# Two-layer sandwich transformer on eight cores: feed-forward inputs transposed by DMA through DRAM instead of by TensorE

## What was changed

For the second to eighth pass, the transposes on TensorE and their copies from PSUM are gone. SyncE stores each normalised tile (XS0) to a DRAM tensor `s_x` of 1024 x 1024 bf16, and after the last `up` matmul of a pass issues eight transposing DMAs, each of 128 columns, into XF0. Statistics and normalisation of all eight tiles now lie in the gate-up stretch, at units 4 and 5 of every six; before, two were there and six in the down stretch. The loads of their inputs move with them. TensorE waits for the transposing DMAs at the end of the down stretch. The first pass is as before.

```diff
@@ tensor_program, down(B)
-                    if B < 7 and j < 7:
-                        for jj in ((0, 1) if j == 0 else (j + 1,)):
-                            x_tile(xf_unit(B + 1, jj))
                 if B < 7:
-                    for jj in (6, 7):
-                        wait_free(pe, ("X", xf_unit(B + 1, jj)))
+                    pe.wait_ge(S["xf_tr"], 128 * (B + 1))
@@ vector_program, gate_up(B)
-                    if B < 7 and i in (42, 45):
-                        u = xf_unit(B + 1, (i - 42) // 3)
+                    if B < 7 and i % 6 == 4:
+                        u = xf_unit(B + 1, i // 6)
                         x_stats((u,))
                         normal([("x", u)], 1)
@@ vector_program, down(B)
-                    us = (xf_unit(B + 1, j + 2),) if B < 7 and j < 6 else ()
-                    if us:
-                        x_stats(us)
                     settle()
+                    if B < 7 and j == 3:
+                        dv.wait_ge(S["xst"], xf_unit(B + 1, 7) + 1)
...
-                    normal([("w", idx)] + [("x", u) for u in us])
+                    normal([("w", idx)])
@@ scalar_program
-                if u >= 2:
+                if 2 <= u < 42:
                     wait_fill(ac, ("X", u - 2))
+                elif u >= 42:
+                    ac.wait_ge(S["xs_st%d" % (u % 2)], 16 * ((u - 40) // 2))
...
-                    if B < 7 and i in (43, 46):
-                        normalise(xf_unit(B + 1, (i - 43) // 3))
+                    if B < 7 and i % 6 == 5:
+                        normalise(xf_unit(B + 1, i // 6))
...
-            def down(B):
-                for j in range(8):
-                    if B < 7 and j < 7:
-                        for jj in ((0, 1) if j == 0 else (j + 1,)):
-                            x_evac(xf_unit(B + 1, jj))
-                        if j < 6:
-                            normalise(xf_unit(B + 1, j + 2))
@@ sync_program
+            def x_store(B, j):
+                u = xf_unit(B, j)
+                if j == 0 and B > 1:
+                    sp.wait_ge(S["xf_tr"], 128 * (B - 1))
+                sp.wait_ge(S["xst"], u + 1)
+                sp.dma_start(out=rows(s_x, j), in_=A[:, XS0(u):XS0(u) + 1024]).then_inc(S["xs_st%d" % (u % 2)], 16)
@@ sync_program, gate_up(B)
-                    if hc == 19 and B < 7:
-                        for jj in range(3):
-                            xp_load(B + 1, jj)
+                    if hc % 3 == 0 and j and B < 7:
+                        x_store(B + 1, j - 1)
+                    if hc % 3 == 1 and j < 7 and B < 7:
+                        if j == 0:
+                            xp_load(B + 1, 0)
+                        xp_load(B + 1, j + 1)
@@ sync_program, down(B)
-                    if B < 7 and j + 3 < 8:
-                        xp_load(B + 1, j + 3)
+                    if B < 7 and j == 0:
+                        x_store(B + 1, 7)
+                        for i in range(2):
+                            sp.wait_ge(S["xs_st%d" % i], 64 * (B + 1))
+                        for cc in range(8):
+                            sp.dma_start(out=A[:, XF0 + cc * 1024:XF0 + (cc + 1) * 1024], in_=s_x[:, cc * 128:(cc + 1) * 128],
+                                         transpose=True).then_inc(S["xf_tr"], 16)
```

More of the change, by code:

```diff
@@ L70, in build_program @@
     tres = internal("tres", [64, 1024], F32)
+    s_x = internal("s_x", [1024, 1024], BF16)
     es = contextlib.ExitStack()
@@ L185, in build_program @@
             + ["cx_in%d" % i for i in range(2)] + ["xc_st%d" % i for i in range(2)]
-            + ["l1w_in%d" % i for i in range(5)]
+            + ["l1w_in%d" % i for i in range(5)] + ["xs_st0", "xs_st1", "xf_tr"]
         )
@@ L911, in attention @@
                         queries(n // 4 + 1, range(8))
[L913 to L917, removed]
             def gate_up(B):
@@ L1039, in scalar_program @@
                 gate_up(B)
-                down(B)
         def gpsimd_program(po):
```

## What the kernel has to compute

```python
x = x + _layernorm(_L0_attn_ref(_layernorm(x), Wq, Wk, Wv))          # causal attention, one head
x = x + _layernorm(_L0_ffn_ref(_layernorm(x), w_gate, w_up, w_down)) # feed-forward, hidden 3072
x = x + _layernorm(_L1_attn_ref(_layernorm(x), ...))                 # attends the last 32 tokens only
x = x + _layernorm(_L1_ffn_ref(_layernorm(x), w_gate, w_up, w_down))

def _L0_ffn_ref(x, w_gate, w_up, w_down):       # int32 weights times 1/127
    gate = jnp.einsum('bsd,hd->bsh', x, wg)
    up = jnp.einsum('bsd,hd->bsh', x, wu)
    h = jax.nn.silu(gate) * up
    return jnp.einsum('bsh,dh->bsd', h, wd)
```

## The kernel as it stood

| | before |
|---|---|
| median of 3 runs | 2854.83 us (2851.59 to 2917.1) |
| profiled execution, its own time | 2855.15 us |
| its span, slowest core | 2853.6 us (all cores 2838.8 to 2853.6) |
| TensorE busy with matmuls | 2643.5 us, 93% |
| VectorE / ScalarE / GpSimd busy | 43% / 25% / 18% |
| gate-up matmuls (L388) | 1356.0 us |
| down matmuls (L408) | 672.8 us |
| data moved by DMA | 354.78 MB, mean 124 GB/s |

### One profiled run, no edit

The page is one execution under the profiler, slowest core; times in us unless marked ns, Lnnn a source line. Parts: engine busy times, 40 slices in busy tenths (PEclk is TensorE's granted clock), DMA queues, the critical chain, the costliest instruction groups (busy, mean ns, idle before and its releaser), DMA issues.

```text
span 2853.6 us, 39725 instructions; the slowest of 8 cores (2838.8 to 2853.6 us)
## 1 busy us (share of the span) xinstructions
PE 2643.5 (93%) x13280; PEld 1229.9 (43%) x13280; DVE 1219.4 (43%) x3575; ACT 708.0 (25%) x942; POOL 504.4 (18%) x252
## 2 busy tenths in 40 slices
PE   4879967997999999999999998988999999999998
PEld 2434433443444444444444443443444444444443
DVE  3144434443135455545544554333554444253123
ACT  2333223322112222122212222443222212121110
POOL 0011111111001332233123310210133022010002
PEclk9989988998999999999999999999999999999999
DMA  9199799855532334234323436712333423332211
GB/s 193 29 161 195 113 158 182 159 134 141 133 133 104 111 123 157 99 132 150 124 96 133 155 119 203 141 52 77 142 113 119 148 104 106 126 114 71 81 67 74
DMA packets 95625, 354.78 MB, mean 124 GB/s; under 512 B 9888, under 2 KB 9888, under 8 KB 94336
## 3 DMA queue, kind: packets, MB, share of 16 engines
q1 hardware_dynamic: 84480, 297.71, 30.5%
q0 software_dynamic: 10944, 54.53, 15.2%
HBM read 339.35 MB, written 103.02 MB: 155 GB/s over the span
## 4 chain that ended last, share of the span: by engine, by line
PE 79%; DVE 7%; DMA 4%; issue 3%; ACT 2%; another core or an unknown queue 2%; SPq 1%; POOL 1%; DVEq 0%; ACTq 0%; POOLq 0%
PE PS L388 42%; PE PS L408 23%; PE PS L324 3%; PE PS L300 3%; PE PS L279 3%; PE PS L267 2%; DMA A<-x_in 2%; PE PS L257 1%; DVE BNS L570 1%; DVE BNS L567 1%; PE PS L345 1%; DVE NT L588 1%; SPq L1250 1%; DMA A<-xb 1%
## 5 line engine op out<-in xcount | busy, mean ns | idle before, releaser
L388 PE MATMUL PS<-A 128*128 128x512 bf16 x6144 | 1356.0, 383 | 36.8 <-DVE A L692 27.6
L388 PEld LDWEIGHTS PS<-A 128*128 128x128 bf16 x6144 | 602.5, 99 | 774.8 <-issue 73.0
L408 PE MATMUL PS<-A 128*128 128x512 bf16 x3072 | 672.8, 379 | 3.2 <-DVE A L692 3.2
L692 DVE SCALAR_TENSOR_TENSOR A<-PS,A 128x512 bf16<-128x512 f32 x384 | 264.6, 691 | 706.2 <-PE PS L388 597.3
L408 PEld LDWEIGHTS PS<-A 128*128 128x128 bf16 x3072 | 298.4, 98 | 354.6 <-issue 4.5
L928 ACT ACTIVATE A<-PS 128x512 f32<-128x512 f32 x384 | 226.4, 593 | 751.5 <-PE PS L388 734.1
L1096 POOL TENSOR_TENSOR A<-A 128x1024 f32<-128x1024 f32 x64 | 150.3, 2349 | 1135.8 <-DVE A L744 1135.8
L861 ACT ACTIVATE A<-PS 128x512 bf16<-128x512 f32 (+5 forms) x246 | 177.3, 728 | 596.1 <-PE PS L257 300.5
L1061 POOL TENSOR_TENSOR A<-A 128x1024 f32<-128x1024 f32 x32 | 75.1, 2346 | 590.8 <-ACT A L903 547.4
L567 DVE BATCH_NORM_STATS2 BNS<-A 128x6 f32<-128x512 f32 x160 | 110.0, 687 | 131.5 <-DMA A<-x_in 45.7
L857 ACT ACTIVATE A<-A,NB,RS 128x1024 bf16<-128x1024 f32 x96 | 117.9, 1235 | 166.7 <-DVE NB L604 166.7
(11 more groups left out here) (97 smaller groups left out, 1385.1 us busy)
## 6 DMA issues: line engine op xcount, KB each, us to landing
A<-s_gu SPq DMA_DIRECT2D x192, 512.0 KB, 3.5
A<-x_in SPq DMA_DIRECT2D x64, 512.0 KB, 16.4
A<-xa SPq DMA_DIRECT2D x64, 512.0 KB, 5.5
A<-xc SPq DMA_DIRECT2D x64, 512.0 KB, 4.9
s_gu<-gu POOLq DMA_DIRECT2D x24, 1024.0 KB, 16.0
xa<-A SPq DMA_DIRECT2D x32, 512.0 KB, 17.2
xb<-A SPq DMA_DIRECT2D x32, 512.0 KB, 2.6
A<-xb SPq DMA_DIRECT2D x32, 512.0 KB, 4.6
```

The source lines that it names most:

```text
L388: ins = pe.matmul(bank(2 * (k % 3) + sel), A[:, w + cc * 128:w + (cc + 1) * 128], A[:, XF0 + cc * 1024 + half * 512: XF0 + cc * 1024 + (ha ...
L408: ins = pe.matmul(bank(2 * (k % 3) + dh), A[:, H0 + hc * 1024 + j * 128: H0 + hc * 1024 + (j + 1) * 128], A[:, WD0 + hc * 1024 + dh * 512: ...
L692: dv.scalar_tensor_tensor(out=A[:, H0 + hc * 1024 + half * 512: H0 + hc * 1024 + (half + 1) * 512], in0=bank(2 * (k % 3) + 1), scalar=DQ, ...
```

## A guess before measuring

The prediction took TensorE to bound the feed-forward passes. From 2855 us it took 25 for transposes and 3 for back-to-back statistics and added 7 for the fifth pass: 2834 us, range 2812 to 2890.

## On the chip

New time over old: 1.0338, so slower.

The changed kernel took 3029.41 us (median of 4 runs, 2963.1 to 3144.54) against 2864.01 us for the kernel before (median of 4 runs, 2851.59 to 2917.1). The ratio is 1.0338, 95% interval 1.0271 to 1.0404: slower. The profiled execution took 2968.77 us.

What follows compares the result with a forecast made beforehand.

Steps and rivals of the forecast that it cites:

- TensorE's transposes, 3.6 us in each of seven passes, 25 us in all: Down stretches: removing TensorE's transposes from the critical path gives back 3.6 us a pass, 25 us over seven passes.
- The transposing loads end far ahead of the down work: Down stretches: eight 256 KB transposing loads have some 73 us and should finish before TensorE needs them.
- A plain 512 KB load as bound: Down stretches: a plain 512 KB load lands in 5.5 us, so eight one after the other would be 44 us.
- The rival that they take 12 us each: Down stretches: eight loads need 96 us, end 23 us late in seven passes, about 2995 us; slower by over 2%: 0.19.
- With three PSUM pairs a delay of under two units (7 us) is absorbed: Gate-up stretches: 4.4 us of VectorE statistics per unit move in; PSUM buffering hides delays under two units (7 us).
- The back-to-back statistics near unit 42 disappear (about -3 us): Gate-up, passes with chain work: consecutive tile statistics near unit 42 go away, saving about 3 us in all.
- Pass 4 (the fifth), 5 to 10 us: Fifth pass's 271 us stretch, with 235 us of PE, hangs on short waits; eight more blocks may cost 5 to 10 us.
- the 8 us that I had worked out from it: Down stretches: at the skill's 261 GB/s for a transposing DMA, the 2 MB would take 8 us.

## Review

### Why the prediction was wrong

The main cause of the slowdown is not the DMA transposes but the new place of the tile statistics in VectorE's fixed order. With the statistics, the normalisations and the loads of their inputs put back to their old places, and eight transposing loads per pass still running, the kernel took 0.9928 (0.9902 to 0.9954) of the time before, against 1.0338 (1.0271 to 1.0404) for the full change. The move is thus worth 4% of the time. On one core it cost 61 us in the five passes that carry a layer 1 chain and 44 us in the pass with the layer 1 tail, of which 13 us came from the place of the loads and the rest is put down to that of the statistics.

- **TensorE's transposes, 3.6 us in each of seven passes, 25 us in all: right.** Down stretches went from 86.5 to 82.9 us, and with the move undone the kernel took 0.9928 of the time before (0.9902 to 0.9954), a gain of 0.7% or 21 us.
- **The transposing loads end far ahead of the down work: right, and with more room than I gave.** A plain 512 KB load as bound gave 44 us for eight; they took 15 us from the first issue to the last landing and were ready some 60 us early. With them and the stores left out every gate-up stretch stayed within 2.0 us, and the one run took 2964.34 us (2963.1 and 2968.77 with them). The rival that they take 12 us each, 96 us in all, and run past the down work is refuted. The Trainium skill ("Advanced Engine Details and Errata", "X-Bar Transpose (TRN2)") says that on trn2 such a load is as fast as a regular one. The landing times here agree only in part: a median of 4.6 us for 256 KB, where the plain loads of 512 KB of these passes had medians of 3.7 to 6.4 us.
- **"With three PSUM pairs a delay of under two units (7 us) is absorbed": this step failed.** It prices one delay by itself. In passes 1, 2, 3, 5 and 6 VectorE, ScalarE and GpSimd pass a layer 1 tile round a ring every six units, and VectorE executes in program order. By subtraction the ring took about 18 us before, under the 20.7 us that TensorE needs for six units, so no wait showed it. The block of 5 us, placed behind VectorE's wait for GpSimd, made it 23.16 us. A buffer absorbs a delay that comes once; 2.4 us that come again every six units fill any buffer, and from then on TensorE runs at the ring's pace: six units took 23.2 us in the changed kernel against 20.7 us before. The stretches grew by 7 to 17 us each, 61 us on one core. Moved two units forward, where VectorE otherwise waits for GpSimd, the same statistics left these five stretches from 5.4 us below to 4.5 us above before, 64 us less than in the changed kernel.
- **"The back-to-back statistics near unit 42 disappear (about -3 us)":** hidden by the ring in the changed kernel. With the statistics moved two units forward, the two passes with eight layer 1 tiles in their chain came out 3.0 and 5.4 us below before, which fits it; no run separates it.
- **Pass 4 (the fifth), 5 to 10 us: right in direction, mis-sized; it measured 44 us.** I had called it a pass that hangs on short waits and then charged each block about one microsecond, for eight more blocks where the pass got six (two were there before). About 31 us remain when the loads are mended: in the middle of the pass each of five blocks adds 7 us, against its own length of 5, with TensorE at a lower granted clock (0.92 against 0.96) in part of it. In the layer 1 tail there each engine waits for the one before it, and VectorE is one of them. The rest I missed altogether: the first tile's load was moved to the start of the pass, into the queue behind 10 MB of layer 1 weights. VectorE waited 24.5 us for it, ScalarE for VectorE, and TensorE 17.3 us for a copy that stood behind the normalisation in ScalarE's order. With the first two loads ahead of the weights that wait was gone and the stretch went from 306.3 to 293.2 us.

The forecast was 2834 us with a chance of 0.77 on a change within 2%. The step that I could have checked was there to see before: the period of the layer 1 ring in the chain of VectorE, ScalarE and GpSimd, against TensorE's 20.7 us.

### What to carry to other kernels

When work moves onto an engine that is half idle, find which rings run through that engine, add the new block to the ring's period, and compare it with the bound engine's period for the same number of units; buffers hide a single delay and not a longer period. Put the block where that engine waits inside the ring, not behind the wait. And when a load moves with its consumer, look at what stands ahead of it in its queue at the new place.

### What the runs showed that I had not expected

A transposing DMA held SyncE's queue for 1.30 us at issue (median of eight; 1.16 to 1.51, on another core once 3.1), a plain store of the same 256 KB for 0.34 us. Eight in a row were issued over 10.0 us and landed within 15.0 us, which is 2.1 MB at about 140 GB/s. The Trainium skill ("DMA: Bandwidth & Descriptors", "Latency and other measured facts") has 261 GB/s for a transposing DMA with a non-contiguous middle dimension. The eight loads took 15.0 us and not the 8 us that I had worked out from it; here the pace of the issues alone, 1.43 us apart for 262 KB, sets a bound of 183 GB/s. By the profile's measure they doubled the DMA share of the down stretch, 0.40 against 0.20 without them and the stores, for 105 against 77 GB/s.

Another cost stood beside the change: in pass 0 two of the cores of the changed kernel took 190.3 and 191.1 us for gate-up, the first of them at a mean granted clock of 0.86 with TensorE busy all the time (190.14 of 190.20 us), where the other six took 168.7 to 174.7. What chooses the cores is not shown: two cores had 190 us there too with the statistics back in their old places and with the two loads ahead of the weights, and none had it in the traces of the kernel before, of the kernel without the DMAs, and with the statistics two units forward. It is about 20 us of the slowest core's span, and no part of the main cause.
